# A graph network's first attention pass: quads of picked blocks every six sets in place of eight

**Trace summary.** One profiled execution on the slowest core, in us unless ns is written; L12 is line 12 of the kernel. 1 busy time (PEld: TensorE's weight loads), 2 busy tenths in 40 slices (PEclk: granted clock), 3 DMA queues, 4 the chain that ended last, 5 costly groups with the idle time before them and its releaser, 6 DMA issues. The chain is left out here.

```text
span 5559.6 us, 77284 instructions
## 1 busy us (share of the span) xinstructions
PE 3864.5 (70%) x20656; PEld 3095.1 (56%) x20656; DVE 2740.9 (49%) x9085; ACT 2315.7 (42%) x4851; POOL 3836.4 (69%) x3983
## 2 busy tenths in 40 slices
PE   3888888755334333777777766666666676998885
PEld 2666666734333333577777764556555663555554
DVE  3677777752232222434444455777767764332222
ACT  3665565210000000333333334666656536866662
POOL 6777777517777777477777755777777725777773
PEclk7888888677556556877787778999999988999997
DMA  5444444332221222422222216555655512222221
GB/s 132 114 117 114 116 117 112 100 133 79 52 54 53 52 53 52 142 60 60 61 61 61 60 54 183 159 159 157 159 158 159 158 32 73 60 60 61 60 58 41
DMA packets 404081, 521.01 MB, mean 94 GB/s; under 512 B 102664, under 2 KB 288436, under 8 KB 403276
## 3 DMA queue, kind: packets, MB, share of 16 engines
q0 software_dynamic: 126592, 262.15, 18.8%
q1 hardware_dynamic: 274380, 253.55, 15.2%
q10 hardware_dynamic: 2689, 0.36, 0.1%
HBM read 469.67 MB, written 46.01 MB: 93 GB/s over the span
## 5 line engine op out<-in xcount | busy, mean ns | idle before, releaser
L1861 POOL DMA_INDIRECT arena<-tab_x,idx_a x880 | 831.4, 945 | 314.7 <-issue 267.0
L1171 POOL DMA_INDIRECT arena<-tab_rel,idx_b x782 | 761.1, 973 | 392.7 <-issue 238.0
L770 POOL DMA_INDIRECT arena<-tab,idx_a x784 | 776.2, 990 | 244.8 <-issue 237.1
L529 POOL DMA_INDIRECT arena<-tab_rel,idx_b x782 | 740.6, 947 | 267.9 <-issue 232.0
L1267 POOL DMA_INDIRECT arena<-tab_h,idx_a x686 | 658.6, 960 | 268.4 <-issue 208.7
L1212 PE MATMUL PS<-arena,att 128*128 x1664 | 359.5, 405 | 594.3 <-DMA arena<-tab_rel,idx_b 578.5
L1212 PEld LDWEIGHTS PS<-arena,att 128*128 128x128 f32 x1664 | 336.0, 309 | 618.9 <-issue 618.9
L1189 DVE TENSOR_SCALAR att<-iota_row,drel,wgt 128x128 f32<-128x128 f32 x832 | 223.0, 367 | 693.3 <-PE PS L1212 693.3
L1358 PE MATMUL PS<-arena,H 128*128 128x512 f32 x1200 | 540.4, 605 | 11.4 <-ACT arena L1304 11.4
L628 DVE TENSOR_TENSOR arena<-arena,PS 128x128 f32 x832 | 240.8, 289 | 565.0 <-PE PS L591 484.2
L587 PE MATMUL PS<-arena,att 128*128 x1664 | 364.2, 359 | 202.7 <-POOLq L535 164.0
(11 more groups left out here) (404 smaller groups left out, 8293.9 us busy)
## 6 DMA issues: line engine op xcount, KB each, us to landing
arena<-pair_d SPq DMA_DIRECT2D x220, 256.0 KB
arena<-tab_u SPq DMA_DIRECT2D x880, 64.0 KB
arena<-drel_rows SPq DMA_DIRECT2D x104, 512.0 KB
tab_rel<-arena SPq DMA_DIRECT2D x50, 512.0 KB
arena<-tab_rel,idx_b POOLq DMA_INDIRECT x1564, 2.5
arena<-tab_x,idx_a POOLq DMA_INDIRECT x880
arena<-tab,idx_a POOLq DMA_INDIRECT x784
arena<-tab_h,idx_a POOLq DMA_INDIRECT x686
```

The lines of the kernel that those rows point to most:

```text
L529: pool.indirect_dma_start(out=G[:, o:o + D], out_offset=None, in_=table, in_offset=bass.IndirectOffsetOnAxis(ap=idx_row[:, c:c + 1], axis= ...
L770: pool.indirect_dma_start(out=G[:, o:o + 136], out_offset=None, in_=tab0, in_offset=bass.IndirectOffsetOnAxis(ap=idx_src[:, 8 * s + k:8 * ...
L1171: pool.indirect_dma_start(out=G[:, o:o + D], out_offset=None, in_=table, in_offset=bass.IndirectOffsetOnAxis(ap=idx_row[:, c:c + 1], axis= ...
L1861: pool.indirect_dma_start(out=G[:, o:o + D], out_offset=None, in_=tab_x, in_offset=bass.IndirectOffsetOnAxis(ap=idx_pair[:, 4 * g + u:4 * ...
```

**Old kernel.**

| | before |
|---|---|
| median of 3 runs | 5557.89 us (5553.39 to 5568.97) |
| profiled execution, its own time | 5561.44 us |
| its span | 5559.6 us |
| busy: TensorE, weight loads | 70%, 56% |
| busy: VectorE, ScalarE, GpSimd | 49%, 42%, 69% |
| gathers of this pass (line 770) | 784, from the start to about 1068 us |
| granted TensorE clock, whole span | 0.808 |

**Computes.**

```python
xl = (x @ W).reshape(N, H, C)
a_src = jnp.sum(xl * att_src[None], axis=-1)
a_dst = jnp.sum(xl * att_dst[None], axis=-1)
e = jax.nn.leaky_relu(a_src[src] + a_dst[dst], NEG_SLOPE)
m = jax.ops.segment_max(e, dst, num_segments=N)
ex = jnp.exp(e - m[dst])
denom = jax.ops.segment_sum(ex, dst, num_segments=N)
alpha = ex / (denom[dst] + 1e-16)
out = jax.ops.segment_sum(alpha[:, :, None] * xl[src], dst, num_segments=N)
```

**Change tried.** The schedule of quads goes from eight sets to six. Sets 6 to 101 whose number isn't a multiple of three have their last block picked (two of each three), in place of the odd sets from 9 on. The 25 tiles of a quad are spread five to a set over the first five of six sets. The source numbers of a quad come by two DMAs in place of one, and the waits and counts follow.

```diff
-            NS, QUADS = 4, SETS // 8
+            NS, QS, QUADS = 4, 6, SETS // 6
-            quad_src = src_rows.rearrange("(m u v) e -> m u v e", u=4, v=8)
+            quad_src = src_rows[0:4 * QS * QUADS, :].rearrange("(m h v) e -> m h v e", h=2, v=2 * QS)
             def picked(s):
-                return s >= 8 and s % 2 == 1
+                return QS <= s < QS * QUADS and s % 3 != 0
             def chunks(s):
-                q, v = s // 8 + 1, s % 8
-                return [(q, c) for c in range(min(4 * v, NT), min(4 * v + 4, NT))] if q < QUADS else []
+                q, v = s // QS + 1, s % QS
+                return [(q, c) for c in range(min(5 * v, NT), min(5 * v + 5, NT))] if q < QUADS else []
                     def load_src(q):
-                        sp.dma_start(SRC[q % 2].rearrange("p (u e) -> p u e", u=4),
-                                     quad_src[q, :, 7, P:2 * P].unsqueeze(0).to_broadcast([P, 4, P])
-                                     ).then_inc(s_src[q % 2], 16)
+                        for h in range(2):
+                            sp.dma_start(SRC[q % 2][:, 2 * P * h:2 * P * (h + 1)].rearrange("p (u e) -> p u e", u=2),
+                                         quad_src[q, h, 7::4, P:2 * P].unsqueeze(0).to_broadcast([P, 2, P])
+                                         ).then_inc(s_src[q % 2], 16)
-                        if s % 8 == 1 and 3 <= s // 8 + 1 < QUADS:
-                            q = s // 8 + 1
+                        if s % QS == 1 and 3 <= s // QS + 1 < QUADS:
+                            q = s // QS + 1
-                        q, u = s // 8, s % 8 // 2
+                        q, u = s // QS, s % QS // 3 * 2 + s % 3 - 1
-                            n = s // 2 - 3
+                            n = 4 * (s // QS - 1) + s % QS // 3 * 2 + s % 3
-                            if s % 8 == 7 and s // 8 + 1 < QUADS:
-                                turn(s // 8 + 1)
+                            if s % QS == QS - 1 and s // QS + 1 < QUADS:
+                                turn(s // QS + 1)
```

More of the change, by code:

```diff
@@ L797, in distance @@
                         if j % NA == 0:
-                            act.wait_ge(s_src[q % 2], 16 * ((q + 1) // 2))
+                            act.wait_ge(s_src[q % 2], 32 * ((q + 1) // 2))
                         if j >= 2:
@@ L837, in _ @@
                             copy_weights(s - LAG)
-                        if s % 8 == 7 and s < SETS - 8:
-                            rows_out(s // 8 + 1)
+                        if s % QS == QS - 1 and s // QS + 1 < QUADS:
+                            rows_out(s // QS + 1)
                         c, b = step_of(s)
@@ L863, in _ @@
                             select(j)
-                        if s % 8 == 7 and s < SETS - 8:
-                            rows_back(s // 8 + 1)
+                        if s % QS == QS - 1 and s // QS + 1 < QUADS:
+                            rows_back(s // QS + 1)
                         if s + 2 < SETS and picked(s + 2):
@@ L992, in select @@
                         if c == DVE_TILES[0]:
-                            dve.wait_ge(s_src[q % 2], 16 * ((q + 1) // 2))
+                            dve.wait_ge(s_src[q % 2], 32 * ((q + 1) // 2))
                         if i >= NS:
```

**After the run.** Slower: a run takes 2.0% more time than it did.

The kernel after takes 5675.53 us (median of 8 runs, 5669.95 to 5678.62) against 5558.28 us for the kernel before: the ratio is 1.0205, 95% interval 1.0194 to 1.0216. It is 117 us slower, where 37 us were forecast and 5632 us was the upper end of the range.

What follows compares the result with a forecast made beforehand. The limit was to move from GpSimd's gathers (9.68 us a set) to TensorE: 9.47/0.94 = 10.07 us a set, 0.39 us more, over 96 sets 37 us, giving 5595 us, 8 in 10 between 5552 and 5632.

Steps and rivals of the forecast that it cites:

- The gathers set the pace before: GpSimd's gathers, 1.29 us each, 9.68 us a set, were the limit; 784 become 768, 21 us off GpSimd.
- TensorE becomes the limit: On TensorE, 100 more selecting products, 106 us, bring its work to 9.47 us a set against 9.46 us of gathers.
- 6% idle: Assumed idle share of TensorE, for waits on VectorE and on selections: 9.47/0.94 = 10.07 us a set.
- Some products wait for their selections: On TensorE, one reason it can't be busy without a gap; no size of its own, within the 6% idle.
- GpSimd starts to wait for buffers: At GpSimd's gathers, expected as the limit moves to TensorE; before, 1.5 us of such waiting; no new size given.
- The way to the other side: Fewer gaps raise TensorE's clock, gathers stay the limit, 21 us come off: 5537 us; faster by over 0.3% had 0.13.

**Why the prediction was wrong.**

The main cause of the 117 us: the change makes ScalarE late. ScalarE works in one order, and the selections stand in it ahead of what VectorE and TensorE need for the next sets. Two things delay it, and the first delays VectorE as well.

- **Too few buffers, 53 us.** Five tiles a set meet four selection buffers, so the fifth selection stands still until TensorE has done the first product of the same set: 144.0 us of waits on ScalarE, 54.6 us on VectorE. With a fifth buffer alone the kernel took 5622.6 us in place of 5675.5. The reverse holds: the kernel before with three buffers for its four tiles took 5638.9 us in place of 5562.1 beside it, 77 us more.
- **More selections on ScalarE, the rest, 64 us.** Sixteen quads in place of twelve have 68 more of them, two operations of 0.71 us each, 97 us. With five buffers and ScalarE's selections cut to a quarter of their width, so that three picked blocks in four are not selected anew, the kernel took 5544.5 us, 78 us less and 0.3% faster than before; this takes more off ScalarE than the 97 us. Doing 72 selections more in the old schedule, beside 108 more products, took 5644.0 us, 73 us over the run with those products alone.

The two steps down, 53 and 78 us, are together the 117 us lost and the 14 us by which the run with narrow selections beats the kernel before. What the buffers would cost with narrow selections was not tried, so the split holds in this order of removal only. By which of ScalarE's results the second part reaches the gathers is not settled: with five buffers VectorE's wait for the small exponential was 44.1 us in place of 16.6, but with the 72 added selections it was 13.8 us, and there TensorE's products waited for their selections (73.9 us, against 45.2 with the added products alone). Nor was it tried whether more selections cost as much without more products.

Point by point:

- *The gathers set the pace before, and 16 fewer are worth about 21 us at most.* Right. With ScalarE relieved the gathers waited 0.9 us for buffers and the kernel was 17 us under the runs of before made beside it (5544.5 against 5561.4).
- *TensorE becomes the limit: 100 more products, 106 us, leave it without a gap, and at 6% idle a set takes 10.07 us.* This is the step that failed. The busy time itself was near: 9.16 us a set were measured and 9.47 forecast. But a set took 10.97 us, so TensorE stood idle 16% and not 6%; of 600 us it was busy 501, where it had been 516. The kernel before with 108 more products took 5570.6 us, 0.16% more, and its gathers kept their pace. With five buffers and narrow selections the 100 products of the change were all there too, and the gathers ran free. The forecast took the engine that gained most work as the one that would set the time; what set it was ScalarE's lateness.
- *Some products wait for their selections,* put into a flat 6%. ScalarE's 97 us more were in the change, and the forecast has no term for them. ScalarE was busy only 360 of 600 us, but that share hides that it waits in order: before the change it already stood still 196.8 us for a softmax turn of TensorE (line 853 behind line 1085), 26 times, and the selections of those sets come after that in its order.
- *GpSimd starts to wait for buffers.* This came, 148.9 us in place of 1.5, but for another reason than a full TensorE: VectorE frees the buffers late, as it waits for ScalarE and for products.
- *Five tiles a set* were counted as products only; the four buffers, a line of the code that was shown, were not set against them.
- *The way to the other side: a higher clock shrinks the products.* The mechanism exists: with 108 more products in the old schedule the clock was 0.90 to 0.92 in place of 0.84 to 0.89. In the kernel after TensorE's gaps grew and the clock stayed at 0.83 to 0.86, so the 21 us did not come.

In the trace of the kernel after, one small exponential of ScalarE (at 624.49 us) began 3.04 us after a selection (621.45 us) that had itself waited 2.29 us for a product, with three other operations of ScalarE between them, and VectorE waited 2.33 us for it, though its input had been ready since 622.48 us: nothing passed the selection that stood still. This agrees with the Trainium skill (Perfetto Trace Analysis, section "Tensor Engine Instruction (MATMUL, LD_WEIGHTS)"), which says of the execution queues: "ACT/DVE/GPSIMD are strict FIFO".

**What to carry to other kernels.**

When work per step is packed more densely, count it against the buffers of its ring first: a step that makes more pieces than there are buffers ties its producer to its consumer within the step, and what stands behind the producer in its engine's order is late with it (53 us here). Add up what a change puts on every engine, also on one that is 60% busy: where such an engine stands in a loop of waits, its added time can reach the end (99.5 us more cost 73 us here, on top of the added products), while 108 more products on an engine that is 86% busy cost 9 us. The idle time before the leading engine (here GpSimd's wait for ring buffers) tells in one line whether the followers keep up.

**What the runs showed of the hardware.**

TensorE took 108 more products of 512 columns almost for nothing. Its busy share rose only from 86% to 89% of the same 600 us (516 to 534 us), while the granted clock in these windows rose from between 0.84 and 0.89 to between 0.90 and 0.92, a mean of stretches at 1.2 and at 2.4 GHz. A record of the products took 613 and 632 ns on average in place of 670. How much of the small rise is the clock's was not measured apart. On ScalarE, a quarter of the columns was not a quarter of the time: 397 ns for 128 columns, 717 ns for 512.
